# Block-quantized gated network: three blocks of projections ahead, straight-line code, and a new start for the gate products

### What is the reference?

```python
def fp4_quant_dequant(x):                       # blocks of 16 along the last dim
    xb = x.reshape(x.shape[:-1] + (x.shape[-1] // 16, 16))
    scale = jnp.maximum(jnp.max(jnp.abs(xb), axis=-1, keepdims=True) / 6.0, 1e-12)
    xn = xb / scale
    q = _GRID[jnp.searchsorted(_MID, jnp.abs(xn))] * jnp.sign(xn) * scale
    return q.reshape(x.shape)

def fp4_linear(x, w):
    return jnp.einsum('bsk,nk->bsn', fp4_quant_dequant(x), fp4_quant_dequant(w))

def _L1_ffn_ref(x, w_gate, w_up, w_down):       # 128 -> 352 -> 128
    h = silu(fp4_linear(x, w_gate)) * fp4_linear(x, w_up)
    return fp4_linear(h, w_down)

x = x + _L1_ffn_ref(_layernorm(x), w_gate, w_up, w_down)
```

### Which lines change?

The stage's loops are unrolled, and the semaphores that VectorE preloaded with three small memsets count from zero. TensorE reads `xnT` directly, and the copies to `xs` are gone. Projections and evictions run three blocks ahead; silu and up have two blocks of buffer and the hidden tile three. GpSimd's first three products of block n wait for the add of block n-3, which VectorE issues just ahead of the maxima of block n-1; the fourth waits for the fourth operation of that quantization (L1629). For block 2 the wait is for the quantization of block 0 instead.

```diff
--- before.py
+++ after.py
@@ -1678,161 +1678,128 @@
             NB = 512
             NI = TOK // NB
-            xs = sbq("xs", [P, 2, NB])
-            silu = sbq("silu", [P, 4, INTER])
-            up = sbq("up", [P, 4, INTER])
-            spare = sbq("spare", [P, 3])
-            hid = sbq("hid", [P, 2, 4, INTER])
+            AHEAD = 3
+            silu = sbq("silu", [P, 2, 4, INTER])
+            up = sbq("up", [P, 2, 4, INTER])
+            hid = sbq("hid", [P, 3, 4, INTER])
             hT = sbq("hT", [P, 3, NB])
-            (x_ready, gu_full, gu_ready, h_ready, q_ready, t_full, hT_ready, d_full, x_done, written, chain) = (
-                sem(n) for n in "x_ready gu_full gu_ready h_ready q_ready t_full hT_ready d_full x_done written chain2".split())
-            def blocks(engine, phase):
-                with engine.Fori(0, (NI - 2) // 2) as i:
-                    for k in range(2):
-                        phase(i * 2 + (k + 1), (k + 1) % 2)
-            FREE_T, FREE_D, FREE_X = 3, 1, 1
-            def ahead(engine, phase):
-                with engine.Fori(0, (NI - 2) // 2) as i:
-                    for k in range(2):
-                        phase(i * 2 + k, k)
+            (gu_full, gu_ready, h_ready, q_ready, t_full, hT_ready, d_full, x_done, written, chain) = (
+                sem(n) for n in "gu_full gu_ready h_ready q_ready t_full hT_ready d_full x_done written chain2".split())
             with nc.Block() as block:
                 @block.tensor
                 def _(pe):
-                    def expand(n, par):
-                        pe.wait_ge(x_ready, n + 1)
+                    def expand(n):
                         for k in range(4):
-                            if not known(n, 0) or k >= 2:
+                            if n > 0 or k >= 2:
                                 pe.wait_ge(gu_ready, n * 4 + (k - 1))
+                            rows = xnT[:, n * NB + k * P:n * NB + (k + 1) * P]
                             for j in range(2):
-                                last = pe.matmul(bank[2 * (k % 2) + j][:, 0:INTER], xs[:, par, k * P:(k + 1) * P],
-                                                 wgT[:, j, :], start=True, stop=True)
+                                last = pe.matmul(bank[2 * (k % 2) + j][:, 0:INTER], rows, wgT[:, j, :], start=True,
+                                                 stop=True)
                             last.then_inc(gu_full, 1)
-                    def turn(n, par):
+                    def turn(n):
                         pe.wait_ge(q_ready, n + 1)
-                        pe.wait_ge(hT_ready, n * 3 + 3)
+                        if n > 0:
+                            pe.wait_ge(hT_ready, n * 3)
                         for j, (at, m) in enumerate(KC):
                             for k in range(4):
-                                last = pe.transpose(bank[4 + j][0:m, k * P:(k + 1) * P], hid[:, par, k, at:at + m],
+                                last = pe.transpose(bank[4 + j][0:m, k * P:(k + 1) * P], hid[:, n % 3, k, at:at + m],
                                                     ident)
                             last.then_inc(t_full, 1)
                     def contract(n):
-                        pe.wait_ge(hT_ready, n * 3 + (3 + FREE_T))
-                        pe.wait_ge(x_done, n + 1)
+                        pe.wait_ge(hT_ready, n * 3 + 3)
+                        if n > 0:
+                            pe.wait_ge(x_done, n)
                         for k in range(4):
                             for j, (at, m) in enumerate(KC):
                                 last = pe.matmul(bank[7][:, k * D:(k + 1) * D], hT[0:m, j, k * P:(k + 1) * P],
                                                  wdT[0:m, j, :], start=(j == 0), stop=(j == 2))
                         last.then_inc(d_full, 1)
-                    def phase(n, par):
-                        turn(n, par)
-                        expand(n + 2, par)
-                        contract(n)
-                    for n in range(2):
-                        expand(n, n)
-                    ahead(pe, phase)
-                    for n in range(NI - 2, NI):
-                        turn(n, n % 2)
+                    for n in range(AHEAD):
+                        expand(n)
+                    for n in range(NI):
+                        turn(n)
+                        if n + AHEAD < NI:
+                            expand(n + AHEAD)
                         contract(n)
                 @block.scalar
                 def _(act):
                     def gates(n):
+                        if n >= 2:
+                            act.wait_ge(h_ready, (n - 1) * 4)
                         for k in range(4):
                             act.wait_ge(gu_full, n * 4 + (k + 1))
-                            if not known(n, 0):
-                                act.wait_ge(h_ready, n * 4 + (k - 3))
-                            act.activation(silu[:, k, :], bank[2 * (k % 2)][:, 0:INTER], ACT.Silu)
-                            act.activation(up[:, k, :], bank[2 * (k % 2) + 1][:, 0:INTER],
+                            act.activation(silu[:, n % 2, k, :], bank[2 * (k % 2)][:, 0:INTER], ACT.Silu)
+                            act.activation(up[:, n % 2, k, :], bank[2 * (k % 2) + 1][:, 0:INTER],
                                            ACT.Identity).then_inc(gu_ready, 1)
                     def store(n):
-                        act.wait_ge(d_full, n + 1)
+                        if n > 0:
+                            act.wait_ge(d_full, n)
                         for j, (at, m) in enumerate(KC):
                             act.wait_ge(t_full, n * 3 + (j + 1))
                             act.activation(hT[0:m, j, :], bank[4 + j][0:m, :], ACT.Identity).then_inc(hT_ready, 1)
-                    def phase(n, par):
+                    for n in range(AHEAD):
+                        gates(n)
+                    for n in range(NI):
                         store(n)
-                        gates(n + 2)
-                    for n in range(2):
-                        gates(n)
-                    ahead(act, phase)
-                    for n in range(NI - 2, NI):
-                        store(n)
+                        if n + AHEAD < NI:
+                            gates(n + AHEAD)
                 @block.gpsimd
                 def _(pool):
-                    def fetch(n, par):
-                        if isinstance(n, int):
-                            at = slice(n * NB, (n + 1) * NB)
-                        else:
-                            pool.wait_ge(gu_full, n * 4 - 4)
-                            at = bass.ts(n, NB)
-                        pool.tensor_copy(xs[:, par, :], xnT[:, at]).then_inc(x_ready, 1)
-                    def gate(n, par):
+                    def gate(n):
+                        if n == 2:
+                            pool.wait_ge(q_ready, 1)
+                        elif n > 2:
+                            pool.wait_ge(x_done, n - 2)
                         for k in range(4):
+                            if n > 0 and k == 3:
+                                pool.wait_ge(chain, (n - 1) * 7 + 4)
                             pool.wait_ge(gu_ready, n * 4 + (k + 1))
-                            pool.tensor_tensor(hid[:, par, k, :], silu[:, k, :], up[:, k, :], ALU.mult).then_inc(h_ready, 1)
-                    def phase(n, par):
-                        gate(n, par)
-                        fetch(n + 1, 1 - par)
-                    fetch(0, 0)
-                    fetch(1, 1)
-                    gate(0, 0)
-                    blocks(pool, phase)
-                    gate(NI - 1, 1)
+                            pool.tensor_tensor(hid[:, n % 3, k, :], silu[:, n % 2, k, :], up[:, n % 2, k, :],
+                                               ALU.mult).then_inc(h_ready, 1)
+                    for n in range(NI):
+                        gate(n)
                 @block.vector
                 def _(dve):
                     v = Tally(dve, chain)
-                    def quantized(n, par):
+                    def quantized(n):
                         dve.wait_ge(h_ready, n * 4 + 4)
-                        quantize(dve, v, hid[:, par, :, :].rearrange("p k n -> p (k n)"), 4 * INTER).then_inc(q_ready, 1)
+                        if n > 0:
+                            dve.wait_ge(q_ready, n)
+                        quantize(dve, v, hid[:, n % 3, :, :].rearrange("p k n -> p (k n)"), 4 * INTER).then_inc(q_ready, 1)
                     def add(n):
-                        dve.wait_ge(d_full, n + (1 + FREE_D))
-                        xt = x[:, 4 * n:4 * n + 4, :] if isinstance(n, int) else x[:, bass.ts(n, 4), :]
+                        dve.wait_ge(d_full, n + 1)
+                        xt = x[:, 4 * n:4 * n + 4, :]
                         dve.tensor_tensor(xt, bank[7][:, :].rearrange("p (u d) -> p u d", u=4), xt,
                                           ALU.add).then_inc(x_done, 1)
```

(23 more changed lines are left out.)

### What does the profiler show before the change?

The page is one execution under the profiler, slowest core; times in us unless marked ns, Lnnn a source line. Parts: engine busy times, 40 slices in busy tenths (PEclk is TensorE's granted clock), DMA queues, the critical chain, the costliest instruction groups (busy, mean ns, idle before and its releaser), DMA issues. The chain is left out here.

```text
span 1463.8 us, 23113 instructions
## 1 busy us (share of the span) xinstructions
PE 1188.7 (81%) x6939; PEld 872.9 (60%) x6939; DVE 1102.0 (75%) x3068; ACT 806.2 (55%) x1493; POOL 129.7 (9%) x269
## 2 busy tenths in 40 slices
PE   2888888888874699999999996969989997614686
PEld 2455555555463577777877773428877776502465
DVE  6666666676448677777777774687999999796997
ACT  3555555555443598888988885545444443012342
POOL 0111111111003100000000000000000000001663
PEclk9999999999755699999999997999999999755888
DMA  5000000000000111111111110000000000000000
GB/s 188 1 1 1 0 0 0 0 0 0 1 1 1 34 49 43 43 43 50 43 43 43 43 29 8 0 1 1 1 1 1 1 1 1 0 16 0 8 21 29
DMA packets 22011, 27.39 MB, mean 19 GB/s; under 512 B 1680, under 2 KB 11520, under 8 KB 21952
## 3 DMA queue, kind: packets, MB, share of 16 engines
q1 hardware_dynamic: 21952, 26.67, 6.2%
HBM read 24.44 MB, written 2.23 MB: 18 GB/s over the span
## 5 line engine op out<-in xcount | busy, mean ns | idle before, releaser
L1086 DVE TENSOR_TENSOR ffn_hl<-ffnw_w1n,ffn_hh 128x512 fp32r<-128x512 f32 x256 | 171.9, 690 | 96.7 <-ACT ffn_hh L1068 91.4
L606 ACT ACTIVATE att_prob<-bank 128x384 f32<-128x384 f32 x256 | 111.6, 488 | 151.6 <-PE bank L433 151.6
L1062 ACT ACTIVATE ffnw_w1n<-bank,ffn_b1T 128x512 f32<-128x512 f32 x256 | 176.7, 690 | 28.2 <-PE bank L1028 17.4
L1499 ACT ACTIVATE delta_kwq<-bank 128x512 f32<-128x512 f32 x192 | 107.1, 604 | 121.9 <-DVE delta_corr L1529 82.2
L685 DVE TENSOR_REDUCE att_mx<-bank 128x3 f32<-128x384 f32 x256 | 130.1, 551 | 57.4 <-PE bank L419 57.4
L1068 ACT ACTIVATE ffn_hh<-ffnw_w1n 128x512 fp32r<-128x512 f32 x256 | 161.8, 632 | 8.1
L1446 PE MATMUL bank<-delta_kq,delta_sel 128*128 128x256 f32 x512 | 116.2, 381 | 0.0
L1026 PE MATMUL bank<-ffn_xh,ffn_w1h 128*128 (+1 forms) x256 | 102.9, 402 | 2.2 <-DVE ffnw_w2n L1127 2.2
L1446 PEld LDWEIGHTS bank<-delta_kq,delta_sel 128*128 128x128 f32 x512 | 96.2, 190 | 12.5
L1028 PE MATMUL bank<-ffn_xl,ffn_w1h 128*128 (+1 forms) x256 | 101.8, 398 | 0.0
L1037 PE MATMUL bank<-ffn_hh,ffn_w2l 128*128 128x512 f32 x256 | 101.4, 396 | 0.0
(11 more groups left out here) (234 smaller groups left out, 2607.7 us busy)
## 6 DMA issues: line engine op xcount, KB each, us to landing
ffnw_w2n<-gates SPq DMA_DIRECT2D x64, 256.0 KB, 3.2
x<-in_L_attn_x SPq DMA_DIRECT2D x4, 512.0 KB, 6.4
ffnw_w2n<-in_L_ffn_w SPq DMA_DIRECT2D x1, 2048.0 KB
out_x<-x SPq DMA_DIRECT2D x8, 256.0 KB, 2.2
const<-in_const SPq DMA_DIRECT2D x1, 400.0 KB
fp_wdn<-in_L_ffn_w_down SPq DMA_DIRECT2D x1, 176.0 KB, 2.4
gates<-ffn_gT SPq DMA_DIRECT2D x8, 16.0 KB
fp_wgn<-in_L_ffn_w_gate SPq DMA_DIRECT2D x2, 64.0 KB, 2.1
```

Of the source, the lines that this page charges most:

```text
L606: act.activation(prob[:, g % 2, r, :], bank[A_BANK + r][:, 0:3 * P], ACT.Exp).then_inc(p_ready, 1)
L1062: act.activation(hid[:, n % 4, :], bank[n % 4][:, :], ACT.Gelu_apprx_tanh, bias=b1T[:, n:n + 1]).then_inc(hid_ready, 1)
L1086: dve.tensor_tensor(hl[:, n % 4, :], hid[:, n % 4, :], hh[:, n % 4, :].bitcast(F32), ALU.subtract).then_inc(hl_ready, 1)
L1499: act.activation(to[:, e:e + 2], bank[RING[m % EARLY]][:, :].rearrange("p (e m b) -> p e m b", e=2, b=B), ACT.Identity).then_inc(spread_in, 1)
```

### How fast was the old version?

| What | us |
|---|---|
| Median of three runs (lowest to highest) | 1463.43 (1462.97 to 1465.62) |
| Profiled execution: its own time, its span | 1465.98, 1463.8 |
| First `xs` copies of the stage begin | 1343.20 |
| First projection begins, after the first of two copies (both take 1.17) | 1343.86 |
| VectorE's maxima of blocks 0, 1 and 7 begin | 1353.70, 1365.68, 1444.03 |
| Last add ends | 1460.28 |
| TensorE in block 6, transposes and down projection | 2.82 and 5.39 |
| TensorE in block 7, transposes and down projection | 1.53 and 2.94 |
| TensorE idle before these transposes, block 6 and block 7 | 4.25, 1.77 |

### Faster or slower?

The kernel now needs 0.75% less time.

The median over 20 runs is 1448.08 us (1442.52 to 1457.35), beside 1459.91 us for 20 runs of the kernel before (1451.88 to 1466.97). The ratio is 0.9925, with a 95% interval from 0.9907 to 0.9942: the kernel is faster by 11.8 us on the medians. The three runs of before that were known ahead lay 3.5 us above the median of the twenty.

A forecast was written before the change was run, and what follows sets the result against it. VectorE was taken to bound the stage, much of it contention with GpSimd. From 1463.4 us, 9.0 (blocks), 0.6 (start) and 0.4 (block 0) go and 1.0 (tail) is added: 1454.4 us, range 1450.0 to 1459.0 us.

The forecast's parts named there:

- the fourth product of each block: In VectorE's quantization: it lands on the bitwise operation or on L1636 and should cost about 0.6 us.
- its base: Time of the whole kernel before, from which the sum started: 1463.4 us.
- the start of the stage: Ahead of block 0: the first copy leaves, so 0.6 us go.
- The tail: Last blocks without projections: last transposes and down projection may cost 8.2 us instead of 4.5 us; 1 us charged.
- The period: Maxima of block 1 to those of block 7: six periods of 11.6 us instead of 13.1 us, about 9.0 us go.
- A block without GpSimd: VectorE's block with GpSimd idle, from the maxima to the end of the add: 10.75 us.
- a third product's tail and a narrow operation: Added to each block's time for the third product's tail and a narrow operation that waits for GpSimd: 0.25 us.
- The forecast's way to a slower kernel: TensorE at half clock through the five blocks with projections: 16.2 us a block, about 1475 us; slower by over 0.2%: 0.04.

The follow-up runs named there:

- the kernel with early products: The kernel after without the two waits that place GpSimd's products, hidden buffer still protected: 1455.38 us over 12 runs, ratio 0.9975; an earlier four runs 1448.26 us.

### Why was the prediction right in its mechanism and wrong in its size?

**The main cause of the gain is where GpSimd's products fall in VectorE's quantization.** The forecast said that three of the four products of a block would pass under the maxima and one would still delay an operation, and the runs show it. From the maxima of block 0 to those of block 7 the kernel got 10.0 us faster (90.33 to 80.31 us). The four operations of the quantization on which the products fell before (L1634, L1636, L1638, L1640) give 8.1 us of this: 58.6 us before, 50.5 us after. Another 1.9 us were waits of the maxima, nearly all for the last product of the block, and 0.5 us waits of the adds for TensorE; a narrow operation that now waits for GpSimd takes 1.0 us back. That sums to 9.5 us; the other 0.5 us is not assigned. With the waits that place the products taken away again and all else kept, the kernel took 1455.38 us over 12 runs beside 1448.70 us in the same rounds, and its stage was 6.7 us longer in the trace. An earlier four runs of it had a median of 1448.26 us, though their stage was 6.5 us longer too; three of these four had a high granted clock over the whole execution (0.920 or 0.921), and at such a clock the medians of the two kernels differ by 3.2 us. So the totals show the sign of the difference, and its size rests on the traces.

**What a product costs was forecast right: 0.61 us on the wide operation that it delays.** The forecast was about 0.6 us for the fourth product of each block. A wide two-operand operation takes 2.24 us behind a product and 1.63 us otherwise. With four products among the wide operations, exactly four were longer by 0.61 us. Under the maxima, which read one operand, products run at 0.91 us each and the maxima stay at 1.61 us. The Trainium skill says the same ("SBUF — State Buffer", section "Who interferes with whom"): a reduction never contends with GpSimd on this chip, an operation with two SBUF inputs does, and the one that starts second waits. This case's trace agrees: the bitwise operation (L1634) takes 0.90 us when it starts 0.05 us ahead of a product, which then takes 1.64 us, and 1.50 us when a product is under way. That operation has one input and is delayed by the same 0.6 us all the same.

**The third block ahead is what makes the place possible.** The forecast took it for granted. With two blocks ahead and everything else of the change in place, the six periods from block 1 to block 7 took 77.39 us instead of 68.70 us (78.35 us before), since ScalarE's evictions arrive 2.1 to 5.8 us behind the maxima. The copies and the loops are gone there too, so with two blocks ahead all of that and the waits together gained 1.0 us of the six periods. Three ahead without the placing waits gives 73.5 us. Unrolled loops alone give 78.10 us and a ratio of 0.9998 (0.9972 to 1.0025), so the loops are no part of the gain in the blocks.

**Why the predicted 1454.4 us missed 1448.08 us.** The range began at 1450.0 us. The two terms of the sum that were most wrong are its base, 3.5 us too high, and the start of the stage, charged with 0.6 us where 1.99 us went. With the right base alone the sum would have been 1450.9 us. Four differences make up the 6.3 us; those of the stage come from one trace of each kernel:

- The base, 3.5 us. The sum started from 1463.4 us, the median of three runs; twenty runs have a median of 1459.91 us.
- The start, 1.4 us. The step of the forecast that failed was charging only the first copy's own delay, 0.6 us; the start became 1.99 us shorter. With the first two copies alone put back, the way from the last evictions to the first maxima took 11.55 us again instead of 9.50 us. TensorE then sits idle for 1.68 us instead of 1.05 us ahead of its projections, and the granted clock stays at half, the lower of its two levels, for 6.11 us into them instead of 3.27 us; in the trace before it was 5.96 us. By estimate, 2.84 us more at half clock are 1.4 us of lost work, which with the copy's 0.63 us makes the 2.05 us between those two runs.
- The tail, 0.8 us. 1 us was added for a low clock in the last transposes and down projection; the tail grew by 0.22 us. The charge itself was about right: from the maxima of block 7 to the end of the last add it became 1.1 us longer, since the transposes ran at the low clock (2.82 us instead of 1.53 us) and the down projection at the high one (2.94 us in both). What the forecast had no term for is the end: after the last add 2.6 us passed instead of 3.5 us. SyncE, without its loop, issues the last store 0.2 us sooner, and the store lands 2.16 us after its issue instead of 2.94 us. The other seven stores of before landed after 2.21 to 2.25 us, so most of this is one slow store in one trace, and what slowed it is not shown.
- The period, 0.65 us over six blocks. About 9.0 us was forecast to go, from 11.6 us a block instead of 13.1 us; a block takes 11.47 us, and 11.30 us in block 1. Two small terms were too large. A block without GpSimd was taken at 10.75 us, to the end of its add; to the next maxima it takes 10.67 us (measured in the one block without products of the kernel with early products). And 0.25 us was allowed for a third product's tail and a narrow operation, where the narrow operation lost 0.2 us in five of the blocks.

**TensorE did not become a limit.** The forecast's way to a slower kernel, half clock through the blocks that still have projections, did not happen: the granted clock was 0.85 to 1.00 in those blocks, and VectorE waited for TensorE in no block but the last. It is near, though: with the first two copies put back, two adds waited 0.66 and 0.40 us. The slow case itself was reckoned too low: its 8.12 us of TensorE work a block was read from a window with 44 of a block's 52 matmuls, and windows of the kernel after with 54 of them show 9.00 us at full clock, so twice that is about 18 us a block and not 16.2 us. By its own 16.2 us, five blocks would have ended near 1477 us and not 1475 us.

### What carries over to other kernels?

When GpSimd helps a VectorE that is always busy, look at which of VectorE's operations its instructions overlap, not at how much it works: four products among two-operand operations cost 2.4 us a block here, three of them under a one-operand reduction 0.2 us. Such a place needs inputs that are ready ahead of time, so a deeper lead of the producers and the waits that hold the products back belong together; of the 9.65 us in the six periods, the lead without the waits gave 4.85 us and the waits without the lead 0.96 us. And when single executions spread by 13 us from code that is not changed, compare the changed stage in the traces and take many runs for the total.

### What did the runs show of the hardware that was not expected?

A 0.6 us copy ahead of the first matmuls cost 2.0 us in all. In the three traces with the copy, 11.43 to 11.55 us passed from the last evictions to the first maxima, in the five traces without it 9.37 to 9.50 us, so this repeats, and the granted clock is where it shows. What in TensorE's short idle time decides it was not tried.

A narrow operation of VectorE, 128x88, that takes 0.20 us alone took 0.74 us when a product of 0.93 us was under way (block 0 of the kernel after) and 0.41 us in most other blocks: it waits for the product's end, however little it does itself.

The unchanged stretch from the last attention projection to the mixture's first matmul took 109.5 us (loops unrolled) to 122.6 us (before) in eight traces, and the mean granted clock in it was 0.66 and 0.54 in these two. This spread hides a difference of 6 us in a handful of runs: four runs with early products had a median of 1448.26 us, twelve more 1455.38 us.
